# Graph network, two message-passing layers: first bases from a small load, layer boundary and clears rearranged, a one-hot moved from VectorE to ScalarE

### What does this kernel compute?

```python
# layer 0: messages summed by dst, linear, relu, residual, layernorm
ss, vv = (s[src], v[src])
out0 = C0 * (ss * e0 @ W1 + dot * INV3 @ W2)
m = jnp.concatenate([out0, out1.reshape(-1, 3 * MUL1)], axis=1)
m_agg = jax.ops.segment_sum(m, dst, num_segments=n)
...
x = _layernorm(x + _L0_gnn_ref(x, edge_attr_4, ..., edge_index), axis=-1)
# layer 1: radial network w(edge), gathered rows of a linear map of x
h = jax.nn.relu(edge_length_embedded @ W_fc1 * ...) * RELU_GAIN
w = h @ W_fc2 * ...
y0 = l0[edge_src]; y1 = l1[edge_src]
m0 = w0 * y0 * e0
m1 = (w1 * y0)[:, :, None] * e1[:, None, :]
m2 = (w2 * e0)[:, :, None] * y1
m3 = w3 * jnp.einsum('eud,ed->eu', y1, e1) * INV_SQRT3
s0 = jax.ops.segment_sum(m0, edge_dst, num_segments=N) * inv   # s1, s2, s3 alike
...
x = _layernorm(x + _L1_gnn_ref(...), axis=-1)
```

### What was edited?

The first 24 blocks of layer 0 get their bases from a small load of their own (`SHORT`), with a store and two loads through DRAM ahead of the large load of dst; all other bases are found between blocks 3 and 4. Layer 0's tile after the last block is one instead of five; the rest of the node tiles are spaced 5 and then 4 blocks apart. ScalarE clears `acc` tile by tile for layer 1 when a tile is staged (44 tiles), GpSimd the rest ahead of its wait for the `y` stores, in place of five clears by four engines and queues. The code one-hot is relu(1 - |iota - code|) on ScalarE, three buffers deep, instead of an equality on VectorE, and the order of the node steps on VectorE and ScalarE is changed.

```diff
-LAST = list(range(NE, NT))
+LASTS = (list(range(NT - 1, NT)), list(range(NE, NT)))
+NODE_AT = [GAP - 4 - 5 * (FEW - 1 - FRONT - n) if n < FEW - FRONT else RB - 5 - 4 * (NT - 2 - n) for n in range(NT - 1)]
...
 # SyncE
                     sp.dma_start(idx[h][:], a["src"][LIST0 + h]).then_inc(idx_loaded[0][h], 16)
+                sp.dma_start(dst_soon.bitcast(I32), a["dst"][HT * P:HT * P + SHORT * BE]...).then_inc(dst_soon_loaded, 16)
+                sp.dma_start(rel[:, HT:SOON].bitcast(I32), a["dst_tiles"][:, HT:SOON]).then_inc(rel_soon_loaded, 16)
+                sp.dma_start(sh[:, HT:SOON], a["sh"][:, HT:SOON]).then_inc(sh_soon_loaded, 16)
+                sp.wait_ge(soon_found, 2)
+                sp.dma_start(soon_dram.rearrange("(p o) -> p o", o=1), soon_mins_i).then_inc(soon_stored, 16)
+                sp.wait_ge(soon_stored, 16)
+                sp.dma_start(soon_b, soon_dram...to_broadcast([P, SHORT])).then_inc(soon_loaded, 16)
+                sp.dma_start(soon_row, soon_dram...).then_inc(soon_loaded, 16)
                 sp.dma_start(dst_rows.bitcast(I32), a["dst"]...).then_inc(dst_loaded, 16)
...
 # GpSimd
-                pool.wait_ge(nodes0.staged, NT)
-                nodes0.all_stored(pool, NT)
                 found = load_flags(pool)
+                pool.wait_ge(nodes0.staged, NT)
+                pool.memset(acc_rows[:, 5 * P * CLEARED:], 0.0).then_inc(zeroed1, 1)
+                pool.wait_ge(nodes0.y_stored, 16 * NT)
...
-                pool.memset(fifths[:, 4, :], 0.0).then_inc(zeroed1, 1)
...
 # ScalarE, scale_tile
-                    act.activation(dist, iota_c[:, 0:P], ACT.Abs, bias=lo_t[:, t:t + 1]).then_inc(dist_done, 1)
-                    act.wait_ge(dist_done, t + 1)
                     if t >= 2:
                         act.wait_ge(scaled_done, t - 1)
-                    act.activation(lo_hot[t % 2], dist, ACT.Relu, scale=-1.0, bias=1.0).then_inc(lo_done, 1)
+                    act.activation(lo_hot[t % 2], iota_c[:, 0:P], ACT.Abs, bias=lo_t[:, t:t + 1]).then_inc(apart_done, 1)
+                    n = NH * CHUNKS[PLAN["group_of"][t][3]][4]
+                    if t >= 3:
+                        act.wait_ge(pairs_used, t - 2)
+                    act.activation(code_hot[t % 3][:, 0:n], iota_c[:, 0:n], ACT.Abs, bias=code_t[:, t:t + 1]).then_inc(code_apart, 1)
+                    act.wait_ge(apart_done, t + 1)
+                    act.activation(lo_hot[t % 2], lo_hot[t % 2], ACT.Relu, scale=-1.0, bias=1.0).then_inc(lo_done, 1)
+                    act.wait_ge(code_apart, t + 1)
+                    act.activation(code_hot[t % 3][:, 0:n], code_hot[t % 3][:, 0:n], ACT.Relu, scale=-1.0, bias=1.0).then_inc(codes_built, 1)
...
+                    for t in CLEAR_AT[b]:
+                        act.wait_ge(nodes0.staged, ORDER.index(t) + 1)
+                        if b >= HEAVY_END:
+                            act.wait_ge(chunk_added, len(CHUNKS))
+                        act.activation(in_tiles(acc_rows[:, 5 * P * t:5 * P * (t + 1)]), zeros_over(5), ACT.Copy).then_inc(cleared, 1)
...
-                act.dma_start(in_tiles(fifths[:, 0, :]), zeros_over(NT)).then_inc(zeroed1_dma, 16)
-                act.activation(in_tiles(fifths[:, 1, :]), zeros_over(NT), ACT.Copy).then_inc(zeroed1, 1)
...
 # VectorE
-                    for t in PLAN["tiles"][b]:
-                        if t >= 2:
-                            dve.wait_ge(pairs_used, t - 1)
-                        dve.tensor_tensor(code_hot[t % 2], iota_c, code_t[:, t:t + 1].to_broadcast([P, GC]), ALU.is_equal).then_inc(codes_built, 1)
...
+                    if b == 0:
+                        find_limits()
+                    if b == 3:
+                        find_bases()
+                    if b == 4:
+                        find_margins()
...
-                for part in (2, 3):
-                    dve.memset(fifths[:, part, :], 0.0)
```

More of the change, by code:

```diff
@@ L57 @@
 RN = U * BE * NB // RP
-HI = 17
-HT = HI * U * K
+HT = 306
 HB = HT // K
+LIST0 = HT // H
 RB = BLOCKS - HB
@@ L76 @@
 SUM_SCALE = float(0.5 / np.sqrt(MUL0 + MUL1) / np.sqrt(16.0) / np.sqrt(NR))
+FRONT = 2
+SHORT = 24
 HN = -(-NH * 4 * CN // 5)
-PLACE = (NPAD - HN, NPAD - 2 * HN, 2 * P)
+PLACE = (NPAD - HN, NPAD - 2 * HN, FRONT * P)
 EDGES = (0, 96, 138, 168, 198, 222, 240, 258, 276, 294, 306)
 GROUPED = (4, 3, 2, 2, 1, 1, 1, 1, 1, 1)
+WIDE = (4, 4, 4, 4, 4, 4, 4, 4, 4, 4)
 HOMES = (0, 1, 0, 1, 0, 1, 0, 2, 0, 2)
-CHUNKS = [(lo, min(hi, HT), g, p) for lo, hi, g, p in zip(EDGES, EDGES[1:], GROUPED, HOMES) if lo < HT]
-ORDER = list(range(2, 37)) + [0, 1] + list(range(37, NE))
-NODE_AT = [RB - 6 - 5 * (NE - 1 - n) for n in range(NE)]
+CHUNKS = list(zip(EDGES, EDGES[1:], GROUPED, HOMES, WIDE))
+FEW, GAP = 36, RB - 5 - 4 * (NT - 2 - 36 + FRONT)
+ORDER = list(range(FRONT, FEW)) + list(range(FRONT)) + list(range(FEW, NT - 1))
+NODE_AT = [GAP - 4 - 5 * (FEW - 1 - FRONT - n) if n < FEW - FRONT else RB - 5 - 4 * (NT - 2 - n) for n in range(NT - 1)]
+THIRD = -(-(FRONT * P + HN) // P) - FRONT
 LATE0, LATE1 = 10, 21
@@ L93, in heavy_plan @@
 def heavy_plan():
-    plan = dict(tiles={b: [] for b in range(RB + 1)}, groups={b: [] for b in range(RB + 1)}, pieces={}, copied={}, turned={}, chunk_added={},
+    plan = dict(tiles={b: [] for b in range(RB + 2)}, groups={b: [] for b in range(RB + 2)}, pieces={}, copied={}, turned={}, chunk_added={},
                 zeroed={}, closed_by=[], group_of=[], span=[])
-    free_at, fin_at, b, credit, g = [0, 0, NODE_AT[9] + 6], 0, HEAVY_AT, 0.0, 0
-    for k, (lo, hi, size, place) in enumerate(CHUNKS):
+    free_at, fin_at, b, credit, g = [0, 0, NODE_AT[THIRD - 1] + 6], 0, HEAVY_AT, 0.0, 0
+    for k, (lo, hi, size, place, _) in enumerate(CHUNKS):
         b = max(b, free_at[place])
@@ L120, in heavy_plan @@
         free_at[place], fin_at = last + 4, last + 4
-        assert last + 3 <= (FREE0, FREE1, NODE_AT[35])[place] and last + 3 < NODE_AT[35]
+        assert last + 3 <= (FREE0, FREE1, RB)[place] and last + 3 < NODE_AT[FEW - FRONT]
     return plan
@@ L127 @@
 PIECE_AT = sorted(PLAN["pieces"])
+HEAVY_END = PIECE_AT[-1] + 4
+CLEARED = 44
+CLEAR_AT = {b: [] for b in range(RB)}
+for n, t in sorted(enumerate(ORDER), key=lambda m: NODE_AT[m[0]]):
+    if t < CLEARED:
+        CLEAR_AT[next(b for b in range(max(HEAVY_END, NODE_AT[n] + 2), RB) if len(CLEAR_AT[b]) < 2)].append(t)
 TileBuffers = namedtuple("TileBuffers", "stage x res nrm y pre trn_a trn_b stats mv std rstd")
@@ L209, in build @@
             assert used[0] <= U * K * D
+        used[0] = shared0 + 2 * HT + GC + D
+        aside = carve_tile(after_loop[0].stage, (after_loop[0].trn_a, after_loop[0].trn_b))
         psum_all = ctx.enter_context(nc.psum_tensor("psum_all", [P, 8, 512], F32))
@@ L254, in load_place @@
             _, values = nc.values_load_multi_w_load_instructions(
-                places[0:1, k:k + 1], engines=[DVE], min_val=0, max_val=2 * P - CN,
-                skip_runtime_bounds_check_because="the chunks' bases are held to 0 .. 2 P - CN")
+                places[0:1, k:k + 1], engines=[DVE], min_val=0, max_val=FRONT * P - CN,
+                skip_runtime_bounds_check_because="the chunks' bases are held to 0 .. FRONT P - CN")
             return values[0]
@@ L415, in buffers @@
             def buffers(self, last):
-                return in_loop if last is None else after_loop[last]
+                return in_loop if last is None else after_loop[last] if self.layer == 1 else aside
             def sum_rows(self, last):
@@ L529, in residual @@
                 else:
-                    dve.wait_ge(last_loaded[self.layer], 16 * (NT - NE))
+                    dve.wait_ge(last_loaded[self.layer], 16 * len(LASTS[self.layer]))
                 if self.layer == 0:
@@ L716, in build, with staggered @@
         nodes0, nodes1 = Node("nodes0", 0), Node("nodes1", 1)
-        LAST = list(range(NE, NT))
+        LASTS = (list(range(NT - 1, NT)), list(range(NE, NT)))
         last_loaded = [sem("last_x_loaded"), sem("last_pre_loaded")]
-        def staggered(engine, *steps):
-            for m in range(len(LAST) + len(steps) - 1):
+        def staggered(engine, tiles, *steps):
+            for m in range(len(tiles) + len(steps) - 1):
                 for behind, step in enumerate(steps):
-                    if 0 <= m - behind < len(LAST):
-                        step(engine, LAST[m - behind], m - behind)
+                    if 0 <= m - behind < len(tiles):
+                        step(engine, tiles[m - behind], m - behind)
         dst_loaded, rel_loaded, tables_loaded, weights_loaded, places_loaded = (
@@ L785, in build @@
         h0 = used[0]
-        dist, lo_hot = carve(P), [carve(P) for _ in range(2)]
-        code_hot = [carve(GC) for _ in range(2)]
+        lo_hot = [carve(P) for _ in range(2)]
+        code_hot = [carve(GC) for _ in range(3)]
         assert used[0] <= prod0 + 2 * K * ZW
@@ L858, in rows_in, with node_out @@
```

(101 more changed lines are left out.)

191 lines of the change are left out of this document (96 added, 95 removed).

### What does the profiler show before the change?

The page is one execution under the profiler, slowest core; times in us unless marked ns, Lnnn a source line. Parts: engine busy times, 40 slices in busy tenths (PEclk is TensorE's granted clock), DMA queues, the critical chain, the costliest instruction groups (busy, mean ns, idle before and its releaser), DMA issues.

```text
span 3669.7 us, 103643 instructions
## 1 busy us (share of the span) xinstructions
PE 3261.0 (89%) x36530; PEld 2871.9 (78%) x36530; DVE 2242.8 (61%) x5922; ACT 1201.6 (33%) x3130; POOL 2724.5 (74%) x2840
## 2 busy tenths in 40 slices
PE   4888999899899977667999999999999999999998
PEld 3877888888888866556777777777888888888887
DVE  5555555666666644445666666666666666666665
ACT  3666666655655421111111111111222222222222
POOL 5777777677777777776777777777777777777775
PEclk7999999999999987777999999999999999999999
DMA  4333444445555543333332232223333333333332
GB/s 115 80 80 86 116 117 116 110 124 134 132 136 135 139 123 92 92 81 95 78 78 78 78 78 78 78 78 78 84 85 85 85 85 85 86 87 86 85 85 69
DMA packets 389876, 349.83 MB, mean 95 GB/s; under 512 B 156058, under 2 KB 343823, under 8 KB 389424
## 3 DMA queue, kind: packets, MB, share of 16 engines
q0 software_dynamic: 135648, 231.69, 24.1%
q1 hardware_dynamic: 245111, 111.43, 11.7%
q10 hardware_dynamic: 8880, 3.57, 0.4%
HBM read 319.09 MB, written 24.07 MB: 94 GB/s over the span
## 4 chain that ended last, share of the span: by engine, by line
POOL 45%; issue 24%; PE 21%; DMA 5%; DVE 2%; ACT 2%; POOLq 1%; DVEq 1%; SPq 0%; ACTq 0%
POOL work L316 45%; PE psum_all L370 4%; PE psum_all L1174 4%; PE psum_all L1193 3%; PE psum_all L1180 3%; PE psum_all L374 3%; DMA work<-y_dram,idx 2%; DMA work<-in_x,idx 1%; PE psum_all L499 1%; PE psum_all L381 1%; ACT acc L273 1%; ACT work L1047 1%; DVE work L360 1%; DMA acc<-in_dst 1%; PE psum_all L377 0%
## 5 line engine op out<-in xcount | busy, mean ns | idle before, releaser
L316 POOL DMA_INDIRECT work<-y_dram,idx x1566 | 1491.1, 952 | 477.0 <-issue 431.6
L316 POOL DMA_INDIRECT work<-in_x,idx x1260 | 1225.7, 973 | 415.6 <-issue 367.0
L370 PE MATMUL psum_all<-work 128*128 128x128 f32 x5652 | 871.8, 292 | 329.8 <-DMA work<-in_x,idx 150.0
L370 PEld LDWEIGHTS psum_all<-work 128*128 128x128 f32 x5652 | 750.2, 198 | 469.8 <-DVE work L360 175.8
L1127 ACT ACTIVATE work<-psum_all 100x384 f32<-100x384 f32 x522 | 255.1, 489 | 1294.5 <-PE psum_all L1241 1227.2
L1261 PE MATMUL psum_all<-fc,work 100*128 100x192 f32 x3132 | 651.8, 345 | 0.0
L356 DVE TENSOR_TENSOR work<-psum_all,work 128x384 f32<-128x384 f32 x522 | 291.0, 558 | 587.3 <-DMA work<-y_dram,idx 585.8
L394 DVE TENSOR_TENSOR acc<-acc,psum_all 128x160 f32 x942 | 413.5, 439 | 310.7 <-PE psum_all L374 254.4
L330 DVE TENSOR_TENSOR work<-work,sh 128x384 f32<-128x384 f32 x942 | 526.9, 559 | 84.9
L1261 PEld LDWEIGHTS psum_all<-fc,work 100*128 100x128 f32 x3132 | 497.1, 190 | 91.1 <-issue 91.0
L1047 ACT ACTIVATE work<-work,sh 128x128 f32<-128x128 f32 x1224 | 391.3, 390 | 163.3 <-PE psum_all L1180 156.8
(11 more groups left out here) (130 smaller groups left out, 2553.4 us busy)
## 6 DMA issues: line engine op xcount, KB each, us to landing
work<-in_x SPq DMA_DIRECT2D x120, 320.0 KB
work<-y_dram,idx POOLq DMA_INDIRECT x1566
work<-in_x,idx POOLq DMA_INDIRECT x1260
rad_dram<-work SPq DMA_DIRECT2D x261, 45.0 KB
work<-rad_dram SPq DMA_DIRECT2D x522, 22.5 KB
work<-rad_dram SPq DMA_DIRECT2D x522, 15.0 KB
work<-rad_dram SPq DMA_DIRECT2D x522, 7.5 KB
work<-in_radial SPq DMA_DIRECT2D x87, 90.0 KB
```

What stands on the lines that cost most here:

```text
L316: pool.indirect_dma_start(gat[q][:, k, :], None, table, bass.IndirectOffsetOnAxis(idx[h][:, t:t + 1], 0)).then_inc(landed[q], 16)
L370: pe.matmul(bank[0].rearrange("p (j n) -> p j n", j=4), rows[:, k, 0:P], hots[:, k, 1:5, :], start=(k == 0), stop=(k == K - 1))
```

### How fast was the old version?

| what | before |
|---|---|
| median of 3 runs | 3687.82 us (3685.33 to 3690.42) |
| profiled execution | 3671.46 us, span 3669.7 us |
| busy: PE, DVE, ACT, POOL | 89%, 61%, 33%, 74% |
| chain that ended last | POOL 45%, issue 24%, PE 21%, DMA 5% |
| gathers issued, 500:600, 600:700, 700:800, 800:900 us | 80, 76, 74, 79 |
| gathers issued, 1600:1700 us | 50 |
| DMA share at 30:40 us | 0.97 |

### What did the forecast say?

GpSimd's back-to-back indirect gathers were taken to set the time. Boundary -14, slow first gather -3, start +4 and heavy stage -3 sum to -16 us, giving 3672 us, range 3654 to 3688.

### What happened to the run time?

New time over old: 0.9957, so close to no change.

The changed kernel takes 3672.93 us (median of 5 runs, 3668.02 to 3674.96), the kernel before, timed again beside it, 3688.55 us (5 runs). The ratio is 0.9957, 95% interval 0.9944 to 0.9969: 15.6 us less.

What follows compares the result with a forecast made beforehand.

Steps and rivals of the forecast that it cites:

- the start: Start of layer 0: GpSimd's wait for its second list of indices may grow from 19.95 us; 4 us lost.
- the middle of layer 0: Heavy stage: the one-hot leaves VectorE for ScalarE, and VectorE's relief may let slow gather stretches recover some; 3 us gained.
- the boundary: Between layers 0 and 1: shorter last chain, earlier memset, waiting for y stores alone; 35 us become 21, gain 14 us.
- The slow first gather: First gather of layer 1, 4.1 us long, 3.1 us more than usual: 2 to 3 us gained.
- The feared loss: Heavy stage: ScalarE becomes slowest, 3.95 us a block over 170 blocks; costs about 20 us, with later start 3695 us.

Runs made afterwards that it cites:

- second trace of before: The kernel before, unedited, traced once more in other rounds than the changed kernel; its median there was 3682.88 us, ratio 1.0002.
- first trace of before: The kernel before, unedited, in its original profile: a quick execution of 3671.46 us, traced span 3669.7 us.

### Why was the prediction right on the total, and where its steps were off?

The forecast was 3672 us, the time 3672.93 us. The main term of its sum, 17 us less between the layers, was right in size and in mechanism. Two others were off: the start by about 8 us, and the middle of layer 0 by 3 to 8 us the other way. That they cancelled, so that the total came within 1 us, is luck.

**Main cause: the boundary, sized rightly.** GpSimd's gathers of 128 rows run back to back at about 1.25 us each, 0.95 us of work and 0.30 us of issue, so what shortens GpSimd's idle time shortens the kernel. I forecast 17 us less between the layers. From the last gather of layer 0 to the second of layer 1 it took 39.7 us before and 23.0 us after, 16.7 us less. With the clears and the wait alone put back as they were, it took 34.5 us and the kernel 10.7 us more (ratio to before 0.9986 instead of 0.9957, the difference uncertain by some 6 us): most of the gain is the clear of `acc` out of the gap, and the wait for the `y` stores alone. One last tile instead of five, which I had named first, is worth about 3 us: of the remaining 5.2 us, 2.3 us are a first gather that was held for a shorter time in that run (2.18 us against 4.43 us).

**The slow first gather, right in size.** The forecast took off 2 to 3 us for it, and its 3.1 us went. With VectorE's two memsets added to the changed kernel, a gather that was issued between the two took 7.24 us and ended 0.92 us after the second, and the kernel took 6 us more. Before, the 4.1 us gather ended 0.93 us after VectorE's second memset too (1676.39 us plus 5.29 us). The Trainium skill, SBUF — State Buffer, "Who interferes with whom", says that a VectorE instruction outside its two-port modes and with at most one SBUF input doesn't contend with GpSimd, and that beside one in such a mode whichever of the two issues first has the shared ports for its whole instruction and blocks the other. The four gathers that ran beside the first memset at 0.95 us look like the first case, and the held ones like the second. Neither fits all rows: the two memsets are equal, and the held gather of 7.24 us had been issued 1.03 us before the row of the second memset begins. What makes the two memsets differ is open.

**The start: right in sign, three times too small.** I said that the wait for the second list of indices would grow by 4 us, as the large load of dst moves behind a round trip through DRAM. The wait grew from 20 to 32.5 us, and the gather after it came 11.5 us later than in the second trace of before (12.7 us later than in the first). The round trip alone delayed the issue of the load by 8.0 us (9.7 us against 1.7 us), twice my 4 us, and none of it was hidden. The load also took longer, 24.9 us from issue to use against 19.4 and 20.2 us before; why is not shown. SyncE's chain behind it, from the base store to the issue of the lists, gave back only some 2 us (17.9 us against 19.4 and 20.0 us). With the old start put back the kernel took 3655.04 us (ratio 0.9930), 10 us less than the changed one (uncertain by some 8 us). With the two refills of the lists issued before SyncE waits for the bases, and all else as changed, it took 3650.19 us (0.9916), 15 us less. So the part of the change that gets the first operands ready at 16 us instead of 32 us made the kernel slower, because GpSimd was waiting for something else.

**The middle of layer 0: too small, and for the wrong reason.** I expected 3 us from VectorE's relief when the one-hot moved to ScalarE. The stretch from the 19th gather to the last of layer 0 went from 1603.0 to 1591.9 us (1597.9 us in the first trace of before), 6 to 11 us less. With the one-hot back on VectorE it still took 1591.9 us. What shrank is GpSimd's wait for lists of indices, from 22.0 us (14.3 us in the first trace) to 5.7 us, and to 2.9 us with the one-hot on VectorE. The place fits: from the 419th to the 619th gather, where the longest of these waits lie, it took 268.7 us (266.3 us in the first trace) and takes 257.6 us. Those refills stand in SyncE's queue behind loads and stores that wait for other engines: in the second trace of before, between 600 and 800 us, SyncE waited 77.7 us for TensorE to use up rows (13.1 us at once) and 52 us for VectorE's parts of the radial input; in the changed kernel these were 68.9 and 41 us. What is left of the change there is the new order and spacing of the node steps, the third buffer of the code one-hot, and ScalarE's one-hots and scaled copies built one block ahead. None of these was undone on its own, so which of them is the cause stays open.

**The feared loss did not come.** The strongest way to the other side was ScalarE as the slowest engine of the heavy work. Its two new operations took 443 and 351 ns, against the 380 ns that I estimated, and it was busy 82% of 500:700 us (163.9 of 200 us), so it was not the limit. That is 3.1 us for a block of three gathers, where I had added up 3.65 us: the operations overlap in part (the 644 scaled copies of 389 ns each kept ScalarE busy for 204.8 us, 318 ns apiece). The sum for that loss was also too high by its own terms. 3.95 us against 3.76 us a block over 170 blocks is 32 us, and less the slack of five blocks (19 us) it leaves 13 us and not 20, so about 3688 us and not 3695.

**Layer 1, priced at nothing.** It took 1986.8 and 1991.7 us in two traces of before, and 1996 to 2002 us in six of the changed kernel and its variants (the 2002 us hold the 6.3 us of the gather that the added memsets held). Apart from what it waits for at its start, the change leaves its steps as they were. Some 4 us of this lie behind the last gather (24 us before, 27.6 us in the changed kernel); whether the rest is chance or a cost of the change isn't settled. The comparison of the two first traces alone (3669.7 and 3673.2 us) would have called the change slower.

### What carries over to other kernels?

Follow the engine that sets the time, and ask of each of its idle stretches which transfer ended it and where that transfer stands in the queue that issues it: here small lists of indices stood behind a chain of bulk loads and waits. GpSimd idled 20 to 32 us for them once, of which 10.7 us stayed when they were issued early, and 14 to 22 us more over layer 0 of the kernel before. A load that is made early helps only if what it pushes back isn't the thing waited for. Clears between two phases belong into the first phase, as each tile falls free, and only the store that the next phase reads should be waited for: together that took 11.5 us off the boundary here. A forecast that adds up several small terms can hit the total while its terms miss, so each term is worth a run of its own.

### What did the runs show of the hardware that was not expected?

A VectorE memset of 128x6272 (5.29 us) held a gather's issue on GpSimd until 0.92 to 0.93 us after its own end, in four traces (gathers of 4.10, 4.43, 2.18 and 7.24 us), but another one of the same size, just before it, let four gathers pass at 0.95 us each. The rows of the two memsets begin 6.54 us apart, though each is 5.29 us long. GpSimd's own memset of the same size kept its 5.33 us beside VectorE's second one (1676.39 us against 1673.03 to 1678.36 us).

The issue of a broadcast load of the minima took SyncE 8 to 11 us (9.22 and 8.66 us in the kernel before, 8.08 us in the changed kernel, 10.86 us with the lists issued early), while most issues beside it took 0.3 to 0.5 us. It comes 3 to 6 us behind the issues of the loads of `sh`, which are among the largest of the start (2376 and 612 KB in the changed kernel); that these hold it is not shown. The time of an issue is then part of the chain.

At the end of layer 1 the granted clock of TensorE fell from 1.00 (2.4 GHz) at 3600:3610 us, with TensorE busy 82% of the time, to 0.56, close to the lower level of 1.2 GHz, at 3610:3620 us in the kernel with early lists. It stayed at 1.00 up to the last gathers in both traces of before. The kernel with early lists took 31.7 us from the last gather to the end, against 24 us.
